# Normed and gathered tokens turned by a two-stage DMA path, the freed PSUM bank given to logits and ranks, weights of a tile's own expert not gathered again, and the order of SP's transfers

## Chip, cores and metric

One Trainium2 chip, 8 cores, one program on all of them. Each batch row of 8192 tokens belongs to two cores; a core owns 4096 of them and reads the other 4096 as well. The time is the device time of the slowest core in microseconds (us), the median of the runs shown. Engines: PE (TensorE), DVE (VectorE), ACT (ScalarE), POOL (GpSimd), SP (SyncE).

## What is computed

Input x is 4 x 8192 tokens of 1024 numbers. Shortened:

```python
xn = layernorm(x)
# attention, linear: 16 heads of 64
h = layer_norm(xn, g1, b1)
q, k, v = elu(h @ Wq) + 1, elu(h @ Wk) + 1, h @ Wv
kv, ksum = sum_n k[n] v[n]^T, sum_n k[n]                # over all 8192 tokens of the row
y1 = xn + ((q @ kv) / (q . ksum + eps)) @ Wproj + bproj
s = y1 + fc2(gelu(fc1(layer_norm(y1, g2, b2))))         # hidden 4096
# experts, on xn
shared = (silu(xn @ Wg_s) * (xn @ Wu_s)) @ Wd_s         # 2 x 512
w, e = top2(softmax(xn @ router)); w = w / sum(w)       # 16 experts, width 256
routed = sum_k w_k * (silu(xn @ Wg[e_k]) * (xn @ Wu[e_k])) @ Wd[e_k]
out = x + s * silu(shared + routed)
```

## The kernel before

The program of each engine is written out by hand, with semaphores; an engine works in the order of its own list. Four stages follow each other on PE.

**Attention pass, 46 to 602 us.** A loop over NA = 64 tiles of 128 tokens (NO = 32 own, then the other half's). Per tile i: SP loads `xA` (f32, four buffers; the load of i+4 goes out when `norm(i)` is done, line 336) and stores the own normed tile to `xn_dr` (338). DVE computes statistics and norms to `xtok` (`norm`, 762). PE turns the tile so that features lie on the partitions: eight 128x128 transposes into PSUM bank 4 (`tr`, record line 436). ACT copies the bank into `xnT` (own tiles, kept for the next stages) or `xoT` (two buffers; `tev`, 1159). Then PE makes keys (16 matmuls of 512 columns, banks 0 and 1, line 443), values (16, banks 2 and 3, 443), and adds the products of the tile before into the accumulator, banks 5 to 7 (`acc`, 469). On DVE `u1` (765) empties the key banks and `kf` (775) finishes the keys; ACT computes the exponential (`kexp`) and copies the values (`vev`). In the loop DVE does norm(i+1), u1(i), statistics(i+2), kf(i), and then what `routing(i)` has for this tile.

Routing lies inside this pass. After the values of tile LG_AT = 31 PE computes the router's logits of all 32 own tiles in one piece (256 matmuls of 16 columns, bank 0, line 431). DVE's `routing(i)` spreads softmax, top 2 and weights over the next tiles; after tile RT_AT = 38 PE makes ranks and totals (a triangular and a ones matrix by the 512 picks, banks 0 and 1), which `route_ranks` copies. Then come the tile table (`route_tiles`), the weight rows of each tile (`route_widx`: expert of tile s times 128 plus the partition, in `widx`), and from ID_AT = 43 on, four a tile, 64 one-hot matmuls (bank 7) that yield the token list `tidS`. The picks, sorted by expert and padded to whole tiles, fill up to NJ = 79 tiles. In the background POOL's queue (queue 0) copies the routed experts' weights from f32 to bf16 in 16 transfers, `wt_dr<-wr` (1337), one for every three norms.

**Routed stage, 602 to 1287 us.** `walk_m` sets the same order on every engine: 79 steps (`m_step(s)`, one tile of one expert) between 96 units of the shared expert (64 gate/up, 32 down; `units_before`, 90). For step s POOL gathers 128 token rows (`load_xs`, 1360, three buffers `xsR`) and 128 rows of weights, 1.5 MB (`load_w`, 1352, three buffers `wt`). PE turns step s+1 (`r_tr`, eight transposes, bank 0; DVE's `r_evict`, 1002, copies them to `xsT`), turns the hidden rows of s-1 (558), then gate/up of s (565) and down of s-1 (534). SP stores the results, `ys_dr` (348) and `sh_dr` (343). POOL also scales `xnT` by the tokens' deviations (1369), and loads `kvp` (the projection weights) and `wq_b`. `m_fold` multiplies the kv block into the projection from step 40 on.

**Query stage, 1287 to 1570 us.** Per tile query, denominator and projection; SP loads `xnB` (363), stores y1 (385) and h2 (387), and after h2(7) issues the first transposing load `h2T<-h_dr` (`load_h2`, 374), four tiles in one transfer.

**MLP, 1570 to 2457 us.** For 8 groups of four tiles fc1 (708), GELU on ACT, fc2 (725), and the combination with the experts' output. `load_h2` brings the next group.

The functions:

## Time and profile before

| what | value |
|---|---|
| median of 3 runs | 2478.2 us (2470.72 to 2480.0) |
| the profiled execution, its own time | 2458.41 us |
| its span, slowest core | 2456.9 us (cores: 2432.7 to 2456.9) |
| PE busy | 2269.2 us, 92% |
| PE weight loads | 1081.3 us, 44% |
| DVE busy | 1074.7 us, 44% |
| ACT busy | 832.4 us, 34% |
| POOL busy | 462.8 us, 19% |
| queue 0 (POOL's DMAs) | 218.42 MB, 36.6% of 16 DMA engines |
| queue 1 (SP's DMAs) | 173.28 MB, 21.5% |

The chain that ended last is PE for 80% of the span, DMA for 10% (7% of it `xsR<-xn_dr,tidS`, the token gather), DVE 3%, issue 4%. The span is the slowest core's, from its first to its last record; the execution's own time has 1.5 us more around it. The clock in the rows is the one granted to TensorE, as a share of 2.4 GHz; 0.5 is the lower level, 1.2 GHz. A queue's percentage is the time of its packets as a share of 16 engines over the stretch asked for.

### The profile page before, as it was taken

The page shows a single profiled execution, that of the slowest core. Times are in us where ns is not written, and L with a number is a line of the kernel's source. Part 1 is how long each engine was busy: PE and PEld are TensorE (multiplying, and loading weights), DVE is VectorE, ACT ScalarE, POOL GpSimd, SP SyncE. Part 2 cuts the span into 40 slices and gives each one's busy share as a digit, 9 for nine tenths or more (in the row PEclk, how much of TensorE's full clock was granted, in tenths as well). Part 3 has the DMA queues.
Part 4 walks back from the last instruction along what each step waited for, and adds up shares of the span by engine and source line. Part 5 has one row for each costly group of instructions (what it writes and reads, how often), then busy time and mean ns, then how long its engine had stood idle before and what let it go on. Part 6 is the DMA issues. An engine that isn't in the chain of part 4 may idle for free.

```text
span 2456.9 us, 35681 instructions; the slowest of 8 cores (2432.7 to 2456.9 us)
## 1 busy us (share of the span) xinstructions
PE 2269.2 (92%) x11808; PEld 1081.3 (44%) x12039; DVE 1074.7 (44%) x1750; ACT 832.4 (34%) x1311; POOL 462.8 (19%) x426
## 2 busy tenths in 40 slices
PE   3999978998798999998887999799999999999998
PEld 1555534554344444444433444344444444444443
DVE  3566657886233222322226777232415051432414
ACT  1555534554122222322215777323131312223130
POOL 0000000001233323332334666101001010101000
PEclk9999989999899999999998999899999999999999
DMA  8799935833887877877895666932314141322312
GB/s 167 129 178 155 178 79 104 152 100 81 241 279 254 290 253 253 268 262 250 260 245 125 189 182 182 236 95 90 112 61 150 39 154 53 119 82 90 114 58 103
DMA packets 133458, 394.00 MB, mean 160 GB/s; under 512 B 45280, under 2 KB 45408, under 8 KB 121376
## 3 DMA queue, kind: packets, MB, share of 16 engines
q0 software_dynamic: 37472, 218.42, 36.6%
q1 hardware_dynamic: 95808, 173.28, 21.5%
q8 instruction: 103, 1.69, 0.3%
q14 instruction: 75, 0.61, 0.1%
HBM read 360.49 MB, written 104.60 MB: 189 GB/s over the span
## 4 chain that ended last, share of the span: by engine, by line
PE 80%; DMA 10%; issue 4%; DVE 3%; POOL 1%; ACT 1%; DVEq 0%; POOLq 0%; ACTq 0%; SPq 0%
PE ps L725 18%; PE ps L708 18%; PE ps L443 17%; PE ps L431 11%; DMA xsR<-xn_dr,tidS 7%; PE ps L565 4%; PE ps L680 4%; PE ps L436 2%; PE ps L534 2%; PE ps L609 2%; DMA wk_b<-wkT 1%; PE ps L469 1%; DMA xnB<-xn_dr 1%; DMA wq_b<-wqT 1%; POOL xnT L1369 1%
## 5 line engine op out<-in xcount | busy, mean ns | idle before, releaser
L708 PE MATMUL ps<-h2T,xnT 128*128 128x512 bf16 x2006 | 443.6, 381 | 9.6 <-ACT gel L1318 7.4
L725 PE MATMUL ps<-fc2q,gel 128*128 128x512 bf16 x2008 | 441.2, 379 | 2.1
L708 PEld LDWEIGHTS ps<-h2T,xnT 128*128 128x128 bf16 x2048 | 200.9, 98 | 251.2 <-issue 11.2
L725 PEld LDWEIGHTS ps<-fc2q,gel 128*128 128x128 bf16 x2048 | 200.4, 98 | 241.6
L1318 ACT ACTIVATE gel<-ps,cf_s 128x512 bf16<-128x512 f32 x256 | 175.6, 687 | 310.0 <-PE ps L708 310.0
L1447 POOL DMA_INDIRECT ygD<-ys_dr,posi x64 | 70.7, 1104 | 787.9 <-DVE tD L1135 737.4
L1141 DVE SCALAR_TENSOR_TENSOR tD<-sD,tD 128x1024 f32<-128x1024 f32 x32 | 39.2, 1226 | 369.0 <-ACT sD L1323 366.0
L1352 POOL DMA_INDIRECT wt<-wt_dr,widx x79 | 74.3, 941 | 426.2 <-PE ps L534 410.7
L1323 ACT ACTIVATE sD<-tD 128x1024 f32<-128x1024 f32 x32 | 33.7, 1054 | 356.4 <-DVE tD L1135 356.4
L565 PE MATMUL ps<-wt,xsT 128*128 128x512 bf16 x605 | 151.8, 395 | 2.0 <-issue 0.6
L1234 ACT ACTIVATE sgR<-ps 128x256 bf16<-128x256 f32 x79 | 30.3, 384 | 355.4 <-PE ps L565 355.4
L771 DVE SCALAR_TENSOR_TENSOR uA<-ps,r_t,bkb 128x1024 f32<-128x1024 f32 x64 | 82.1, 1284 | 140.1 <-PE ps L443 139.9
L1046 DVE TENSOR_TENSOR midC<-siC,ps 128x512 bf16<-128x512 bf16 x64 | 44.0, 688 | 222.9 <-PE ps L431 130.5
L680 PE MATMUL ps<-kvp,fqn 128*128 128x512 bf16 x502 | 123.6, 390 | 9.5 <-DVE y1B L1091 9.0
L431 PE MATMUL ps<-xnT,wsg 128*128 128x512 bf16 x502 | 124.8, 392 | 6.8 <-DVE kvblk L991 6.1
L431 PE MATMUL ps<-xnT,wq_b 128*128 128x512 bf16 x501 | 121.2, 383 | 9.5 <-issue 9.1
L443 PE MATMUL ps<-wv_b,xnT 128*128 128x512 bf16 x496 | 117.2, 385 | 6.7 <-DVE wv_b L960 4.6
L443 PE MATMUL ps<-wk_b,xnT 128*128 128x512 bf16 x498 | 116.1, 383 | 6.9 <-DVE wk_b L952 4.6
L609 PE MATMUL ps<-wsd,midC 128*128 128x512 bf16 x499 | 114.2, 379 | 8.8 <-DVE midC L1046 8.1
L443 PE MATMUL ps<-wk_b,xoT 128*128 128x512 bf16 x503 | 117.5, 385 | 4.9 <-DVE cuA L847 3.2
L431 PE MATMUL ps<-xnT,wsu 128*128 128x512 bf16 x503 | 120.1, 379 | 0.4
L1144 DVE TENSOR_TENSOR sD<-yD,ps 128x1024 f32<-128x1024 f32 x32 | 39.1, 1221 | 179.5 <-PE ps L725 179.5
(178 smaller groups left out, 2964.1 us busy)
## 6 DMA issues: line engine op xcount, KB each, us to landing
xA<-x SPq DMA_DIRECT2D x64, 512.0 KB, 6.8
wt_dr<-wr POOLq DMA_DIRECT2D x16, 1536.0 KB, 20.0
ys_dr<-ysR SPq DMA_DIRECT2D x79, 256.0 KB
y_dr<-y1B SPq DMA_DIRECT2D x32, 512.0 KB, 4.4
yD<-y_dr SPq DMA_DIRECT2D x32, 512.0 KB, 3.5
xD<-x SPq DMA_DIRECT2D x32, 512.0 KB
out<-xD SPq DMA_DIRECT2D x32, 512.0 KB, 2.6
xn_dr<-xtok SPq DMA_DIRECT2D x32, 256.0 KB, 7.2
```

What stands on the lines that cost most here:

```text
L431: last = t.matmul(out, lhs(c), rhs(c), start=c == 0, stop=c == NCH - 1)
L436: last = t.transpose(pbf(bank)[:, c * 128:(c + 1) * 128], src.ap()[:, c * 128:(c + 1) * 128], ident)
L443: last = t.matmul(pf(bank + h), lhs(c), rhs3[:, c, h * 512:(h + 1) * 512], start=c == 0, stop=c == NCH - 1)
L565: last = t.matmul(pf(2), xsT[s % 2].ap()[:, c * 128:(c + 1) * 128], wt[s % 3].ap()[:, c * 512:(c + 1) * 512], start=c == 0, stop=c == NCH - 1)
L609: last = t.matmul(pf(6 + h), midC.ap()[:, f * 512 + k * 128: f * 512 + (k + 1) * 128], wsd3[:, f, h * 512:(h + 1) * 512], start=f == 0, st ...
L680: last = t.matmul(pf(5 + n % 3), _t3(fqn[g % 2].ap(), 512)[:, c, k * 128:(k + 1) * 128], kvp3[:, c, h * 512:(h + 1) * 512], start=c == 0, ...
L708: last = t.matmul(pf(o % 4), fc13[:, c, o * 128:(o + 1) * 128], _t3(h2T.ap(), 512)[:, c, :], start=c == 0, stop=c == NCH - 1)
L725: last = t.matmul(pf(bank + h), gel.ap()[:, o * 512 + k * 128: o * 512 + (k + 1) * 128], fc2q[o // 8].ap()[:, (o % 8) * 1024 + h * 512: (o ...
L771: v.scalar_tensor_tensor(uA.ap(), pf(0, 1024), r1_t.ap()[:, i:i + 1], bkb1.ap(), op0=ALU.mult, op1=ALU.add).then_inc(a_u1, 1)
L1318: s.activation(gel.ap()[:, o * 512:(o + 1) * 512], pf(o % 4), AF.Gelu, bias=cc("f1b", o)).then_inc(d_gl, 1)
L1352: g.indirect_dma_start(out=wt[s % 3].ap(), out_offset=None, in_=wt_dr, in_offset=bass.IndirectOffsetOnAxis(ap=widx.ap()[:, s:s + 1], axis= ...
L1447: g.indirect_dma_start(out=ygD[k].ap(), out_offset=None, in_=ys_dr, in_offset=bass.IndirectOffsetOnAxis(ap=posi.ap()[:, i:i + 1], axis=0)) ...
```

## The change

**Turning.** In the attention pass SP issues a transposing transfer from `xtok` (SBUF) to `xnT` or `xoT` (SBUF) right after the norm, ahead of the x load (`turn`); PE's `tr` and ACT's `tev` go, `xoT` has three buffers, and `keys(i)` waits for the transfer. In the routed stage the same in two steps: POOL gathers a token tile into `xsR` (now two buffers), and SP, when that has landed and gate/up of s-3 is done, turns it into `xsT` (now three), `turn_xs(s+2)` at step s, ahead of the y store. `r_tr` and `r_evict` go.

**Bank 4.** It is free now. The logits of own tile i, eight matmuls, follow the values and `acc` of each tile; ranks, then totals (one tile later), then the one-hot sums go through bank 4 as well. Softmax starts at tile 32 instead of 31, the ranks at 39 instead of 38, the one-hot products at 45 instead of 43. `route_ids` moves from behind the loop into tile 62.

**Norms.** DVE norms tile i+2 at the head of iteration i (before i+1), with the statistics one tile further ahead too. The weight copies go out every 3.5 norms in place of 3.

**Weights.** `route_widx` adds 16 to the expert of tile s where tile s-3 (the same one of the three buffers) has the same expert; the row numbers then lie past 2047, and the gather of the weights has a bounds check at 2047 that leaves such rows out, without an error. The tile uses what stands in the buffer.

**Starts.** The first gathers wait each for what they need (`a_k`, `t_tid`, `a_nm`, `a_v`, `a_u1`) and no longer for the kv block; weights of s = 0 go ahead of its tokens. PE's wait for the kv block moves from ahead of the first shared unit into it.

**SP's order in the query stage.** h2(i-1) is stored behind y1(i), and the first `h2T` comes in four loads of 128 tokens at i = 8 to 11 (`load_h2_first`) instead of one at i = 7.

```diff
-RT_AT = 38
+RT_AT = 39
 FOLD_AT = 40
-ID_AT = 43
+ID_AT = 45
...
-    xoT = [Z.alloc(f"xoT{i}", [128, D], BF16) for i in range(2)]
+    xoT = [Z.alloc(f"xoT{i}", [128, D], BF16) for i in range(3)]
...
-    xsR = [Z.alloc(f"xsR{i}", [128, D], BF16) for i in range(3)]
-    xsT = [Z.alloc(f"xsT{i}", [128, D], BF16) for i in range(2)]
+    xsR = [Z.alloc(f"xsR{i}", [128, D], BF16) for i in range(2)]
+    xsT = [Z.alloc(f"xsT{i}", [128, D], BF16) for i in range(3)]
...
         for i in range(4):
             e.dma_start(out=xA[i].ap(), in_=tok_rows(x_d, i)).then_inc(a_x[i], 16)
+        def turn(i):
+            if i < NO:
+                dst = xnT4[:, i // 4, :, (i % 4) * 128:(i % 4 + 1) * 128]
+            else:
+                dst = _t3(xoT[i % 3].ap(), 128)
+                if i - 3 >= NO:
+                    e.wait_ge(a_v, i - 2)
+            e.dma_start(out=dst, in_=xtok[i % 4].ap(), transpose=True).then_inc(a_tr[i % 4], 16)
         for i in range(NA):
             e.wait_ge(a_nm, i + 1)
+            turn(i)
             if i + 4 < NA:
...
+        def turn_xs(s):
+            e.wait_ge(r_xs[s % 2], 16 * (s // 2 + 1))
+            if s >= 3:
+                e.wait_ge(r_gu, s - 2)
+            e.dma_start(out=_t3(xsT[s % 3].ap(), 128), in_=xsR[s % 2].ap(),
+                        transpose=True).then_inc(r_tr[s % 3], 16)
         def m_step(s):
+            if s + 2 < NJ:
+                turn_xs(s + 2)
             if s >= 2:
                 e.wait_ge(r_ye, s - 1)
                 e.dma_start(out=tok_rows(ys_dr, s - 2),
                             in_=ysR[s % 2].ap()).then_inc(r_yst[s % 2], 16)
+        turn_xs(0)
+        turn_xs(1)
...
+        def load_h2_first(k):
+            if k == 0:
+                for j in range(2):
+                    e.wait_ge(r_yst[j], 16 * ((NJ + 1 - j) // 2))
+            e.wait_ge(b_hst[k], 16)
+            e.dma_start(out=_t3(h2T.ap(), 512)[:, :, k * 128:(k + 1) * 128],
+                        in_=tok_rows(h2_dr, k), transpose=True).then_inc(d_h2q, 16)
+        def store_h2(i):
+            e.wait_ge(b_h2, i + 1)
+            e.dma_start(out=tok_rows(h2_dr, i), in_=h2B[i % 4].ap()).then_inc(b_hst[i % 4], 16)
...
-            e.wait_ge(b_h2, i + 1)
-            e.dma_start(out=tok_rows(h2_dr, i), in_=h2B[i % 4].ap()).then_inc(b_hst[i % 4], 16)
-            if i == 7:
-                load_h2(0)
+            if i:
+                store_h2(i - 1)
+            if 8 <= i < 12:
+                load_h2_first(i - 8)
...
-        def tr(j):
-            t.wait_ge(a_nm, j + 1)
-            if j:
-                t.wait_ge(a_ev, j)
-            transpose8(4, xtok[j % 4]).then_inc(a_tr, 1)
-
-        tr(0)
...
         def keys(i):
-            t.wait_ge(a_ev, i + 1)
+            t.wait_ge(a_tr[i % 4], 16 * (i // 4 + 1))
             if i == 0:
...
             if i:
                 t.wait_ge(a_u1, i)
-            if i == LG_AT + 1:
-                t.wait_ge(t_lgc, 1)
-            if i == RT_AT + 1:
-                t.wait_ge(t_rkc, 1)
...
             if i >= 2:
                 keys(i)
-            if i and i + 1 < NA:
-                tr(i + 1)
...
                 acc(i - 1)
-            if i == LG_AT:
-                t.wait_ge(a_u1, i + 1)
-                t.wait_ge(s_rw, 16)
-                for j in range(NO):
-                    last = mm8(pf(0)[:, j * 16:(j + 1) * 16], lambda c: xnT_a(j, c),
-                               lambda c: rwb.ap()[:, c * 16:(c + 1) * 16])
-                last.then_inc(t_lg, 1)
+            if i < NO:
+                if i == 0:
+                    t.wait_ge(s_rw, 16)
+                mm8(pf(4)[:, i * 16:(i + 1) * 16], lambda c: xnT_a(i, c),
+                    lambda c: rwb.ap()[:, c * 16:(c + 1) * 16]).then_inc(t_lg, 1)
             if i == RT_AT:
-                t.wait_ge(a_u1, i + 1)
+                t.wait_ge(t_lgc, 1)
                 t.wait_ge(t_m, 1)
-                t.matmul(pf(0), ltri, mbA.ap(), start=True, stop=True)
-                t.matmul(pf(1), ones, mbA.ap(), start=True, stop=True).then_inc(t_rk, 1)
+                t.matmul(pf(4), ltri, mbA.ap(), start=True, stop=True).then_inc(t_rk, 1)
+            if i == RT_AT + 1:
+                t.wait_ge(t_rkc, 1)
+                t.matmul(pf(4), ones, mbA.ap(), start=True, stop=True).then_inc(t_rk, 1)
             if ID_AT < i <= ID_AT + 16:
+                if i == ID_AT + 1:
+                    t.wait_ge(t_rkc, 2)
                 for n in range(4 * (i - ID_AT - 1), 4 * (i - ID_AT)):
                     t.wait_ge(t_oh, n + 1)
-                    t.matmul(pf(7)[:, 260:260 + 2 * NS], ohp[n % 4].ap(), ohs[n % 4].ap(),
-                             start=False, stop=False).then_inc(t_idm, 1)
+                    t.matmul(pf(4)[:, 0:2 * NS], ohp[n % 4].ap(), ohs[n % 4].ap(),
+                             start=n == 0, stop=n == 2 * NO - 1).then_inc(t_idm, 1)
...
-        def r_tr(s):
-            t.wait_ge(r_xs[s % 3], 16 * (s // 3 + 1))
-            if s:
-                t.wait_ge(r_te, s)
-            transpose8(0, xsR[s % 3]).then_inc(r_trd, 1)
...
-                t.wait_ge(r_te, s + 1)
+                t.wait_ge(r_tr[s % 3], 16 * (s // 3 + 1))
                 t.wait_ge(r_w[s % 3], 16 * (s // 3 + 1))
...
             if f == 0:
+                if g == 0:
+                    t.wait_ge(a_kvb, 1)
                 t.wait_ge(c_dg, g + 1)
...
+            v.wait_ge(t_lg, NO)
+            v.tensor_copy(lgA.ap(), pf(4)).then_inc(t_lgc, 1)
...
-                                 op0=ALU.mult, op1=ALU.add).then_inc(t_rkc, 1)
-            v.wait_ge(t_rkc, 1)
+            v.tensor_copy(rkA.ap(), pf(4)).then_inc(t_rkc, 1)
+        def route_totals():
+            v.wait_ge(t_rk, 2)
+            v.tensor_copy(ei_of(toA), pf(4).rearrange("p (i e) -> p i e", e=16)).then_inc(t_rkc, 1)
+            v.wait_ge(t_rkc, 2)
+            own.then(v.tensor_tensor_scan(cuA.ap(), cc("seg", 0, 512), toA.ap(), 0.0,
+                                          op0=ALU.mult, op1=ALU.add))
...
-            own.mark(v.tensor_scalar(widx.ap(), sm[:, 320:400], cc("iop"), None, op0=ALU.add))
+            own.then(v.tensor_scalar(sm[:, 320:400], sm[:, 320:400], 15.0, None, op0=ALU.min))
+            own.then(v.tensor_tensor(e80.ap()[:, 0:77], sm[:, 323:400], sm[:, 320:397],
+                                     op=ALU.is_equal))
+            own.then(v.scalar_tensor_tensor(sm[:, 323:400], e80.ap()[:, 0:77], 16.0,
+                                            sm[:, 323:400], op0=ALU.mult, op1=ALU.add))
+            own.mark(v.tensor_scalar(widx.ap(), sm[:, 320:400], 128.0, cc("iop"),
+                                     op0=ALU.mult, op1=ALU.add))
...
+            v.wait_ge(t_idm, 2 * NO)
+            own.then(v.tensor_copy(tidF.ap(), pf(4)[:, NS:2 * NS]))
+            v.scalar_tensor_tensor(tidS.ap(), pf(4)[:, 0:NS], 128.0, tidF.ap(),
                                    op0=ALU.mult, op1=ALU.add).then_inc(t_tid, 1)
...
         for i in range(NA):
-            if i + 1 < NA:
-                norm(i + 1)
+            if i + 2 < NA:
+                norm(i + 2)
             u1(i)
             if i == 1:
                 v_weights()
-            if i + 2 < NA:
-                stats(i + 2)
+            if i + 3 < NA:
+                stats(i + 3)
             kf(i)
-            if i + 2 < NA:
-                v2(i + 2)
+            if i + 3 < NA:
+                v2(i + 3)
...
-        def r_evict(s):
-            v.wait_ge(r_trd, s + 1)
-            if s >= 2:
-                v.wait_ge(r_gu, s - 1)
-            v.tensor_copy(xsT[s % 2].ap(), pbf(0)).then_inc(r_te, 1)
...
-        def tev(j):
-            s.wait_ge(a_tr, j + 1)
-            if j < NO:
-                dst = xnT4[:, j // 4, :, (j % 4) * 128:(j % 4 + 1) * 128]
-            else:
-                dst = xoT[j % 2].ap().rearrange("p (c t) -> p c t", t=128)
-                if j - 2 >= NO:
-                    s.wait_ge(a_v, j - 1)
-            s.activation(dst, pbf(4).rearrange("p (c t) -> p c t", t=128),
-                         AF.Copy).then_inc(a_ev, 1)
...
-            g.wait_ge(a_nm, 3 + 3 * e)
+            g.wait_ge(a_nm, 3 + (7 * e) // 2)
...
         def load_w(s):
             if s >= 3:
                 g.wait_ge(r_d, s - 2)
             g.indirect_dma_start(
                 out=wt[s % 3].ap(), out_offset=None, in_=wt_dr,
-                in_offset=bass.IndirectOffsetOnAxis(ap=widx.ap()[:, s:s + 1], axis=0)
-                ).then_inc(r_w[s % 3], 16)
+                in_offset=bass.IndirectOffsetOnAxis(ap=widx.ap()[:, s:s + 1], axis=0),
+                bounds_check=last_row, oob_is_err=False).then_inc(r_w[s % 3], 16)
...
         def load_xs(s):
-            if s >= 3:
-                g.wait_ge(r_trd, s - 2)
+            if s >= 2:
+                g.wait_ge(r_tr[(s - 2) % 3], 16 * ((s - 2) // 3 + 1))
             g.indirect_dma_start(
-                out=xsR[s % 3].ap(), out_offset=None, in_=xn_dr,
+                out=xsR[s % 2].ap(), out_offset=None, in_=xn_dr,
                 in_offset=bass.IndirectOffsetOnAxis(ap=tidS.ap()[:, s:s + 1], axis=0)
-                ).then_inc(r_xs[s % 3], 16)
...
-        g.wait_ge(a_kvb, 1)
+        g.wait_ge(a_k, NA)
+        load_w(0)
         g.wait_ge(t_tid, 1)
-        for s in range(3):
-            load_xs(s)
-            load_w(s)
+        g.wait_ge(a_nm, NA)
+        load_xs(0)
+        g.wait_ge(a_v, NA)
+        load_w(1)
+        load_xs(1)
+        g.wait_ge(a_u1, NA)
+        load_w(2)
+        load_xs(2)
...
```

PE in the attention pass (an own tile in the steady loop; `xtok` holds the normed tokens, `xnT` the turned ones). Before:

```order
L436 MATMUL ps<-cb_s,xtok_67 128x128 [waits a_nm,a_ev]
L436 MATMUL ps<-cb_s,xtok_67 128x128 x7
L443 MATMUL ps<-wv_b,xnT 128x512 [waits a_vev]
L443 MATMUL ps<-wv_b,xnT 128x512 x15
L469 MATMUL ps<-vS_73,kS_71 128x129 [waits a_ks,a_vev]
L469 MATMUL ps<-vS_73,kS_71 128x129 x7
L443 MATMUL ps<-wk_b,xnT 128x512 [waits a_ev,a_u1]
L443 MATMUL ps<-wk_b,xnT 128x512 x15
```

Of the change:

```order
L475 MATMUL ps<-wk_b,xnT 128x512 [waits a_tr1,a_u1]
L475 MATMUL ps<-wk_b,xnT 128x512 x15
L475 MATMUL ps<-wv_b,xnT 128x512 [waits a_vev]
L475 MATMUL ps<-wv_b,xnT 128x512 x15
L494 MATMUL ps<-vS_73,kS_71 128x129 [waits a_ks,a_vev]
L494 MATMUL ps<-vS_73,kS_71 128x129 x7
L463 MATMUL ps<-rwb,xnT 128x16 x8
L475 MATMUL ps<-wk_b,xnT 128x512 [waits a_tr2,a_u1]
```

The eight transposes ahead of the values are gone, the keys wait for the turn (`a_tr`) instead of ACT's copy, and eight logit matmuls stand behind the accumulation.

SP at the same place (`xtok` to `xn_dr` is the store of the normed tile). Before:

```order
L336 DMA xA_60<-x 128x1024 [waits a_nm]
L338 DMA xn_dr<-xtok_64 128x1024
L336 DMA xA_61<-x 128x1024 [waits a_nm]
L338 DMA xn_dr<-xtok_65 128x1024
L336 DMA xA_62<-x 128x1024 [waits a_nm]
```

Of the change:

```order
L341 DMA_TRANSPOSE xnT<-xtok_64 128x8x128 [waits a_nm]
L347 DMA xA_60<-x 128x1024
L349 DMA xn_dr<-xtok_64 128x1024
L341 DMA_TRANSPOSE xnT<-xtok_65 128x8x128 [waits a_nm]
L347 DMA xA_61<-x 128x1024
L349 DMA xn_dr<-xtok_65 128x1024
```

The turn now goes ahead of the x load and the store on SP's queue, and it is what waits for the norm.

SP in the middle of the routed stage (`ysR` are results of a tile, `shC` those of the shared expert). Before:

```order
L348 DMA ys_dr<-ysR_119 128x1024 [waits r_ye]
L348 DMA ys_dr<-ysR_120 128x1024 [waits r_ye]
L348 DMA ys_dr<-ysR_119 128x1024 [waits r_ye]
L343 DMA sh_dr<-shC_124 128x1024 [waits c_t]
L348 DMA ys_dr<-ysR_120 128x1024 [waits r_ye]
```

Of the change:

```order
L361 DMA_TRANSPOSE xsT_115<-xsR_111 128x8x128 [waits r_xs0,r_gu]
L369 DMA ys_dr<-ysR_120 128x1024 [waits r_ye]
L354 DMA sh_dr<-shC_125 128x1024 [waits c_t]
L361 DMA_TRANSPOSE xsT_113<-xsR_112 128x8x128 [waits r_xs1,r_gu]
L369 DMA ys_dr<-ysR_121 128x1024 [waits r_ye]
L354 DMA sh_dr<-shC_126 128x1024 [waits c_t]
```

Ahead of each y store there is now a turn, which waits for its token gather (`r_xs`) and for gate/up of an earlier step (`r_gu`).

## Rows read from the trace of the kernel before

**Rows 1.** stage windows; columns: window, its length, each engine's busy us (instructions), clock, DMA
```profile
46.00:602.00 556.00, 517.61 (x3316) 270.80 (x3378) 373.60 (x703) 269.43 (x443) 11.09 (x19) 0.97 0.67 127
602.00:1287.00 685.00, 613.00 (x3296) 294.08 (x3362) 200.45 (x401) 164.80 (x246) 225.34 (x224) 0.96 0.80 258
1287.00:1570.00 283.00, 249.78 (x1165) 112.77 (x1187) 194.45 (x338) 185.09 (x325) 149.92 (x107) 0.94 0.68 178
```

**Rows 2.** waits of TensorE: us in total, times, longest
```profile
PE ps L436 <- DMA xsR<-xn_dr,tidS: 39.5, 24, 10.6
PE ps L436 <- DVE xtok L762: 27.4, 7, 18.2
...
PE ps L534 <- DVE hTR L1015: 13.0, 6, 2.5
...
PE ps L443 <- DVE cuA L847: 3.2, 1, 3.2
```

**Rows 3.** timeline of PE, a steady attention tile; start us, busy us, line, operation
```profile
88.40 0.61 PE L436 MATMUL ps<-cb_s,xtok 128*128 128x128 bf16 x8
88.84 3.62 PE L443 MATMUL ps<-wv_b,xnT 128*128 128x512 bf16 x15
...
96.22 0.61 PE L436 MATMUL ps<-cb_s,xtok 128*128 128x128 bf16 x8
```

**Rows 4.** a stretch of the one-hot tiles, columns as in rows 1
```profile
507.00:515.00 8.00, 7.95 (x53) 4.22 (x52) 7.04 (x20) 4.28 (x7) 0.00 (x0) 1.00 0.20 67
```

**Rows 5.** timeline of PE at the logits and after
```profile
303.95 5.11 PE L431 MATMUL ps<-rwb,xnT 128*128 128x16 bf16 x196
...
320.96 5.82 PE L443 MATMUL ps<-wk_b,xoT 128*128 128x512 bf16 x15 [1.32 <-DVE lgA L814]
...
345.54 5.30 PE L443 MATMUL ps<-wv_b,xoT 128*128 128x512 bf16 x16
```

**Rows 6.** the transposing load of h2T, all eight; then queue 1 from 1731.5 to 1738.5
```profile
L374 SPq DMA_TRANSPOSE h2T<-h_dr x8: 3754/3977/6651, 1393.9 to 2284.4; - x8
...
DMA to landing us min/median/max: 6.0/6.0/8.7
...
q1 hardware_dynamic: 4128, 1.05, 69.0%
```

**Rows 7.** DMA from 150 to 300 us; last the landing of all xA loads
```profile
q0 software_dynamic: 400, 9.44, 56.0%
q1 hardware_dynamic: 5829, 15.96, 34.5%
...
wt_dr<-wr POOLq DMA_DIRECT2D x7, 1536.0 KB, 20.2
...
DMA to landing us min/median/max: 3.4/6.8/21.0
```

**Rows 8.** timeline of PE in the routed stage, one step and a unit
```profile
712.04 1.03 PE L534 MATMUL ps<-wt,hTR 128*128 128x512 bf16 x4
712.90 1.89 PE L431 MATMUL ps<-xnT,wsg 128*128 128x512 bf16 x8
...
716.36 0.61 PE L436 MATMUL ps<-cb_s,xsR 128*128 128x128 bf16 x8
...
716.91 1.89 PE L565 MATMUL ps<-wt,xsT 128*128 128x512 bf16 x8
718.64 1.03 PE L534 MATMUL ps<-wt,hTR 128*128 128x512 bf16 x4
```

**Rows 9.** queue 0 from 620 to 1200 us; a token gather in the chain
```profile
q0 software_dynamic: 16223, 126.51, 65.7%
...
682.20 7.58 DMA xsR<-xn_dr,tidS
```

**Rows 10.** end of the query stage: chain of waits, then PE
```profile
1544.47 14.62 DMA xnB<-xn_dr
...
1569.97 5.28 PE L708 MATMUL ps<-h2T,xnT 128*128 128x512 bf16 x12 [7.35 <-ACT gel L1318]
```

81 lines of the change are left out of this document (32 added, 49 removed).

## Prediction

> **What bounds it.** The page's slices show TensorE at 9 tenths nearly throughout, so a gain must come from its work or from its idle and half-clock time. Read the stage windows first for where that is [rows 1]: attention pass (46 to 602 us) 38 us idle, routed stage (602 to 1287) 72 us idle at clock 0.96 with the DMA engines at 0.80 of their time, query stage (to 1570) 33 us idle at 0.94. The rest is the MLP, untouched. The waits then name what was late [rows 2]: gathered tokens 39.5 us, normed tokens 27.4. The PE timeline gives prices. All sums stand against the profiled execution, 2458.4 us. The three timed runs lie higher (median 2478.2, 19.8 above it, 0.8%), so I add the sum to 2478.2. About 0.5% (12 us) is what a measurement of this kernel can tell from no change.
>
> **Attention pass, 64 tiles.** A steady tile takes 7.82 us, from 88.40 to 96.22, and the eight transposes 0.44 of it, to 88.84 [rows 3]. Without them it is 7.38. 62 of them stand in the loop: **-28 us** (ScalarE's copy of them goes too; TensorE waited for it only at the start). In the 16 tiles with one-hot matmuls VectorE is busy 7.04 of 8 us [rows 4], 7.1 of the 8.10 that such a tile takes; that is under the new 7.66, so it does not take over.
>
> Logits: before, 256 narrow matmuls stand in one lump from 303.95 to 320.96, 17.0 us, and the next keys run 5.82 us instead of 3.62, partly at half clock [rows 5]. The first 196 took 5.11 us, 26 ns each. Eight behind each of 32 tiles are 6.7 us, 8 with their edges: 19.2 - 8 = **-11 us**. The logits' own bank (4, freed by the transposes) takes their copy off the keys' path.
>
> Routing: TensorE waited for a norm that stood behind VectorE's routing steps, 27.4 less the 18.2 of the start = 9.2 us, for the ranks 3.2 [rows 2], and lost 1.7 to half clock after one wait (5.30 against 3.62 [rows 5]). Now norms run two tiles ahead, and ranks leave from bank 4. What is late next is `u1`, which frees the key banks, behind the two longest steps in a row: I leave 3 us. **-11 us**.
>
> Ends: keys(1) no longer wait for a copy, and the first gate matmuls of the next stage no longer for the kv block (the block's diagonals, which come behind it, still hold the next ones): **-5 us**.
>
> The price is the DMA. No row shows an SBUF-to-SBUF transpose; nearest is h2T from DRAM, 1 MB: SP held 3.75 to 4.0 us, landed 6.0 us after issue, 4128 packets taking 69% of 16 engines for 7 us = 4.8 us [rows 6]. A turn moves a quarter: ring time 1.2 us. Below that I have no reason for it, so 1.2 is the low end; the high end is the whole transfer's price, 4.8 ring and 4.0 SP. I take 1.2, since the packet count, not the source, made up the time in the row, and about 1.3 for SP, which has 7.38 us per tile and only two issues of 0.4 besides.
>
> What matters is what a turn queues behind. In 150 to 300 us SP's queue takes 34.5% of 150 us for 19.2 tiles (of 7.82 us), 2.7 us a tile, and the weight copies 56.0% for 6.4 copies (one in three tiles), 13.1 us each, in 400 packets, so 3.4 us of an engine per packet [rows 7]. At the new pace one copy falls on 3.5 tiles, 25.8 us, and they ask 13.1 + 3.5 x (2.7 + 1.2) = 26.8 us: full, where it was 0.90. A copy lands 20.2 us after issue, and an x load 6.8 in the middle and 21.0 at most against 3.4 [rows 7]: small packets wait for the large ones. The turn issued one tile (7.4 us) into a copy comes behind it: 20.2 + 2.7 + 1.2 = 24.1, so 16.7 after its norm. Keys two tiles on need it 13.4 after the norm (two tiles less the 1.3 us by which the norm follows the keys before). So 3.3 us late at most; with the part of the 20.2 that is only receipt off, 2.5 us, once per copy: **+40 us** (bounds 0 and 190, the latter with two turns caught). The pass: -28 - 11 - 11 - 5 + 40 = -15.
>
> **Routed stage, 79 steps.** From the rows a unit of the shared expert is 3.46 us, and a step 0.44 transposes, 0.11, 1.73 and 0.86 [rows 8]. TensorE's work is 96 x 3.46 + 79 x 3.14 + 8 (diagonals, fold) = 588; the stage takes 685, so 97 us are waits and half clock. Transposes out: 79 x 0.44 = 35 less, work 553. POOL still gathers tokens two steps ahead behind a weight gather: 7 to 9 us in the chain of waits ([rows 9] has one of 7.58). Before, the transposes of a step needed them one step earlier in TensorE's order; from the end of a down product the old loop is 1.3 issue + 8.5 landing + 3.1 product work = 13 us per 2 steps, 6.5, and more where POOL scales xnT in between, about TensorE's pace: hence the waits. The new loop has a turn more (1.3 SP + 1.2 ring + up to 3 behind gather packets) but spans three steps: 19 / 3 = 6.3, and again more with scaling, against a new pace of 553 / 79 = 7.0. On SP the y store now stands behind the turn's wait for its gather; ysR is needed again 19 us after the down product that starts the loop, the store lands after 16 (1.3 + 8.5 + 1.3, and some 4.5 of its own): covered, narrowly; without that cover ScalarE's eviction and then the down product wait.
> DMA: queue 0 takes 65.7% of 580 us, 381 us, of which 85% by bytes are 68 weight gathers: 4.7 us each [rows 9]. The skip sends row numbers past 2047 where tile s has the expert of tile s-3. Every expert has at least three tiles (8192 picks over 16 experts; by the reference's router 4 or 5 each), so 3 x 16 = 48 are gathered and 31 skipped: per step 0.80 x 8.67 = 6.9 - 31 x 4.7 / 79 + 1.2 = 6.3 us, 0.82 of the new 7.7. Three gathers for a new expert ask some 8 us a step, but three buffers average them.
> Left: VectorE and ScalarE waits of 20 us as now (hTR 13.0 [rows 2] the largest, less for the eviction that went), 8 for the proj load that holds queue 0 (the longest token wait, 10.6 [rows 2], was its), 15 new DMA waits, 13 half clock and edges: 609 against 685: **-76 us** (between 0 and -110).
>
> **Query stage and ends.** SP stored h2(i) before it asked for the next xnB, so in the tail loads went out late into the fc2 transfer: 14.6 us for the last in the chain, and then TensorE waits 7.35 for the GELU of ScalarE, which had its norms to finish [rows 10]. One tile of lag sends each load some 4 us earlier; two of three still meet fc2: **-8 us**. Quarters of h2T move four short holds of SP (the old one 6.65 [rows 6]) into steps with slack: nothing. wq's load behind skipped gathers: **-1**.
>
> **Sum**: -15 - 76 - 8 - 1 = **-100 us**: 2358 beside the profile, **2378 us** as the median.
>
> **Rivals.**
> 1. *All of it is hidden* (0.17): a turn slips in between copies, and routed steps run at TensorE's pace. For: 13.4 us lead against 6.8 median landing [rows 7]. Against: the engines are asked for 26.8 of 25.8 us. It saves 32 of the 40 and 25 more of the routed stage: 2321 us.
> 2. *The routed stage stays at DMA pace* (0.16): gather, then turn, then y store on one SP queue, or the skipped gathers move their bytes all the same (then a step asks 8.1 us). For: 0.80 share and 39.5 us of token waits. Then -20 in place of -76: 2434 us.
> 3. *Slower: turns caught behind the weight copies* (0.12). At `wt_dr<-wr` a copy's packets of 3.4 us hold all 16 engines; a turn has 64 small packets an engine and SP may be held until they move, so the x load and the next turn go out late too and meet the next copy. Price: 12 us for each of 16 copies, half clock included, instead of 2.5: 2378 + 152 = 2530 us. It decides from 8.8 us a copy on (then nothing is gained). For: 21.0 us landings, and a ring at 1.04. Against: the copies were spread from 3 to 3.5 tiles, and two or three free tiles follow each caught one.
> By the Trainium skill ("DMA: Bandwidth & Descriptors", queues, rings and completion order) an engine takes turns between its queues packet by packet; that would give this rival its mechanism, and the landings above agree.
> 4. *Slower: a turn costs what the whole h2T load costs* (0.05), 4.8 us of ring and 4.0 of SP: 3.5 tiles then ask 13.1 + 3.5 x 7.5 = 39 us, 11.3 a tile, and a routed step 6.9 - 1.8 + 4.8 = 9.9: 3 us more for each of 52 tiles, 1.2 more for each of 79 steps, less the 14 of ends, query stage and wq: +237, about 2715 us.
> The Trainium skill ("VectorE: DVE Perf Modes", the three transpose paths) puts a 128x128 turn at 1309 ns by DMA and 390 ns by TensorE, a rule against this change; by it a turn of eight blocks would be 10.5 us and its time past this rival's, while the h2T row has 32 blocks in 6.0 us and the PE rows eight in 0.44.
>
> **How the numbers follow.** Forecast 0.50 (its own range 2345 to 2412), rivals 0.17, 0.16, 0.12, 0.05. Faster by over 0.5%: 0.50 + 0.17 + 0.14 = 0.81; within: 0.04 (edges of 2 and 3); slower: 0.10 + 0.05 = 0.15. The range 2310 to 2446 takes in the first three cases.
>
> **What would show it.** A steady attention tile of 7.4 us where no copy runs; one PE wait of about 2.5 us on a DMA transpose after each `wt_dr` issue (0 for rival 1, over 8 for 3); SP holding about 1.3 us per turn (4 or more: rival 4); the attention pass about 15 us shorter, the routed stage 609 us; queue 0 there some 146 us of engine time lighter (if not, the skip does nothing); no PE wait over 3 us at the ranks; MLP unchanged at 887. I am wrong if the routed stage stays above 650, or if PE waits for transposes in the attention pass exceed 100 us.

## The result, and the profile after

The changed kernel takes 2504.04 us (median) beside 2471.89 us for the kernel before in the same runs; the ratio is 1.0112, 95% interval 1.0093 to 1.0132. It is slower by 1.1%, where the prediction said 2378 us and gave slower a chance of 0.15. Disturbed runs are left out of the ratios and ranges.

Stage windows of the changed kernel's slowest core (core 2), columns as in [rows 1], cut where the stages end here:

```profile
46.00:617.00 571.00, 495.20 (x2828) 244.59 (x2886) 364.71 (x682) 205.15 (x376) 13.96 (x22) 0.95 0.85 153
617.00:1341.00 724.00, 595.23 (x2666) 261.59 (x2719) 153.66 (x337) 159.62 (x245) 226.68 (x221) 0.92 0.75 205
1341.00:1607.00 266.00, 243.66 (x1140) 110.20 (x1161) 183.18 (x334) 179.46 (x316) 145.94 (x105) 0.95 0.68 177
```

In the routed stage TensorE has 630 fewer instructions but nearly the same busy time (595 against 613 in [rows 1]), since its clock fell from 0.96 to 0.92, and the stage grew from 685 to 724 us. One core is not enough here: where turns are late differs by core. So this table takes the mean of all eight cores of one profiled execution. "Attention" is the time of the pass's last value products from the start, "routed" runs from the first to the last gate/up product of the experts, "query" from there to the first fc1 product, "MLP" is from there to the end. The 21 to 24 us between the end of the pass and the first gate/up product stand in no column. Waits are TensorE's, except the last column; those for turns in the attention pass are counted from 80 us on, behind the start. Kernels e1 to e10 are the experiments below.

| kernel | attention | routed | query | MLP | span | waits for turns, attention | all waits, routed | of these for tokens | ScalarE's wait for y stores |
|---|---|---|---|---|---|---|---|---|---|
| before | 592.6 | 656.0 | 274.4 | 899.6 | 2446.3 | 0 | 62.0 | 39.9 | 0 |
| changed | 588.4 | 701.6 | 263.8 | 897.8 | 2473.0 | 34.0 | 117.7 | 39.9 | 220.8 |
| e1 store ahead of turn | 606.9 | 667.1 | 261.7 | 898.4 | 2455.8 | 48.5 | 93.0 | 71.5 | 4.5 |
| e2 routed turned by TensorE | 593.4 | 636.5 | 266.2 | 897.7 | 2417.4 | 35.7 | 46.1 | 22.1 | 0 |
| e3 no skip | 601.1 | 781.8 | 261.2 | 896.9 | 2562.7 | 42.7 | 180.8 | 76.8 | 347.5 |
| e4 before, skip only | 595.2 | 640.4 | 267.2 | 899.6 | 2425.8 | 0 | 49.9 | 26.0 | 0 |
| e5 y store by ScalarE | 592.8 | 704.3 | 262.0 | 897.2 | 2477.7 | 36.2 | 126.7 | 103.7 | 0 |
| e6 e5, tokens ahead | 585.4 | 717.6 | 270.9 | 897.3 | 2492.6 | 31.5 | 137.9 | 58.4 | 0 |
| e7 e2, tokens ahead, quarters | 578.5 | 621.3 | 265.5 | 897.9 | 2387.2 | 27.7 | 34.3 | 2.2 | 1.7 |
| e8 before, skip, tokens ahead, h2 order | 593.4 | 627.7 | 266.9 | 896.9 | 2408.6 | 0 | 34.8 | 3.3 | 0.8 |
| e9 four experts | 565.7 | 626.1 | 262.6 | 897.6 | 2373.5 | 13.6 | 60.9 | 12.2 | 74.0 |
| e10 e7 again | 586.6 | 621.4 | 265.7 | 897.0 | 2394.4 | 34.2 | 34.3 | 2.2 | 1.9 |

The attention pass of one and the same kernel came out at 578.5 (e7) and 586.6 (e10), so a few us there tell nothing.

The loss is in one place: the routed stage, +45.6 us where -76 was forecast. TensorE's waits there rose by 55.7 us, the transposes that went saved 35, and the rest (some 25) is half clock after waits: busy time fell only from 593 to 582 us on the mean of the cores, not by the 35.

DMA queues of the whole span, from the page of the changed kernel; before it was 218.42 MB and 36.6% on queue 0 and 173.28 MB and 21.5% on queue 1:

```profile
q1 hardware_dynamic: 246912, 210.79, 32.7%
q0 software_dynamic: 37472, 169.67, 29.1%
```

The skip does what it says: 48.75 MB less, 31 gathers of 1.5 MB. Queue 0 takes 729 us of 16 engines instead of 899. But queue 1 takes 819 instead of 528: 291 us more, with 64 + 79 = 143 turns, is 2.0 us for each, not 1.2. (What other transfers take longer beside the turns is in this figure.)

Waits of the changed kernel, core 2, in the attention pass (first two) and in the routed stage; columns as in [rows 2]:

```profile
PE ps L475 <- DMA xoT<-xtok: 50.7, 9, 23.0
PE ps L475 <- DMA xnT<-xtok: 16.8, 3, 13.2
...
ACT ysR L1243 <- DMA ys_dr<-ysR: 209.8, 32, 18.1
DVE midC L1061 <- ACT siC L1257: 150.3, 17, 19.1
...
POOL xsR L1365 <- DMA xsT<-xsR: 86.1, 19, 12.7
PE ps L621 <- DVE midC L1061: 51.0, 8, 17.1
...
PE ps L575 <- DMA xsT<-xsR: 29.3, 11, 6.0
PE ps L554 <- DVE hTR L1034: 29.3, 10, 5.1
```

Read from the bottom up, TensorE waits for a turn directly for only 29.3 us. It waits 51.0 us for `midC`, which VectorE could not make for lack of `siC` from ScalarE; and ScalarE had `siC` in its list behind `ysR`, for which it stood 209.8 us, waiting for a y store to leave its buffer. A piece of the timeline shows the chain at work; columns as in [rows 3], other engines' rows are those of their own:

```profile
803.75 4.67 SPq L361 DMA_TRANSPOSE xsT<-xsR  x1
808.41 3.57 PE L575 MATMUL ps<-wt,xsT 128*128 128x512 bf16 x8 [6.00 <-DMA xsT<-xsR]
808.51 0.83 SPq L369 DMA_DIRECT2D ys_dr<-ysR  x1
808.92 0.97 POOL L1365 DMA_INDIRECT xsR<-xn_dr,tidS  x1 [6.43 <-DMA xsT<-xsR]
810.71 1.02 ACT L1243 ACTIVATE ysR<-ps 128x1024 bf16<-128x1024 f32 x1 [12.81 <-DMA ys_dr<-ysR]
811.63 0.59 ACT L1257 ACTIVATE siC<-ps 128x512 bf16<-128x512 f32 x1
...
812.39 0.69 DVE L1061 TENSOR_TENSOR midC<-siC,ps 128x512 bf16<-128x512 bf16 x1 [13.90 <-ACT siC L1257]
...
816.06 1.87 PE L554 MATMUL ps<-wt,hTR 128*128 128x512 bf16 x4 [4.07 <-DVE hTR L1034]
```

SP is held 4.67 us in issuing a turn, the y store behind it goes out at 808.51, ScalarE comes free after 12.81 us, VectorE after 13.90, and TensorE, which had waited 6.00 for the turn, waits 4.07 more and runs its next products at half clock (3.57 for 1.89).

In the attention pass the steady tile is what was forecast: 7.38 us in the other half, 7.58 in the own one with its logits (keys at 153.81 and 161.39 on core 0). What is new is seen here, core 2:

```profile
311.43 3.61 PE L475 MATMUL ps<-wk_b,xoT 128*128 128x512 bf16 x16
...
312.75 29.10 SPq L341 DMA_TRANSPOSE xoT<-xtok  x1
...
341.90 4.47 SPq L347 DMA_DIRECT2D xA<-x  x1
341.94 3.57 PE L475 MATMUL ps<-wk_b,xoT 128*128 128x512 bf16 x8 [22.98 <-DMA xoT<-xtok]
```

A weight copy was issued at 305.61. SP is held 29.10 us in one turn; the x load behind it leaves at 341.90; TensorE waits 22.98 us. On core 0 each copy holds one turn for 4.5 to 11 us, and TensorE mostly does not notice. What it does notice is the load of the shared expert's weights (`wsg`, `wsu`), which follows the last copy; core 0:

```profile
467.75 0.52 POOL L1340 DMA_DIRECT2D wt_dr<-wr  x1 [22.43 <-DVE xtok L772]
468.26 0.93 POOL L1344 DMA_DIRECT2D wsg<-wsg  x1
469.19 0.90 POOL L1345 DMA_DIRECT2D wsu<-wsu  x1
...
482.66 12.56 SPq L341 DMA_TRANSPOSE xoT<-xtok  x1
...
499.04 5.48 PE L475 MATMUL ps<-wk_b,xoT 128*128 128x512 bf16 x16 [12.06 <-DMA xoT<-xtok]
```

On seven of the eight cores TensorE waits 11.0 to 13.0 us for a turn in this place.

### The profile page after: what moved, and what is told of

Same layout as the page of the kernel before. It is cut to its first block, busy times and chain, and to the rows that moved or that the text cites. A ratio compares the mean times of both kernels' runs of the same rounds, so it can differ in the third digit from the quotient of the medians.

```text
span 2505.8 us, 33071 instructions; the slowest of 8 cores (2439.8 to 2505.8 us)
## 1 busy us (share of the span) xinstructions
PE 2230.4 (89%) x10680; PEld 1022.0 (41%) x10895; DVE 1014.1 (40%) x1673; ACT 763.3 (30%) x1247; POOL 466.9 (19%) x426
## 3 DMA queue, kind: packets, MB, share of 16 engines
q0 software_dynamic: 37472, 169.67, 29.1%
## 4 chain that ended last, share of the span: by engine, by line
PE 69%; DMA 19%; issue 5%; DVE 4%; SPq 1%; POOL 1%; ACT 1%; DVEq 0%; ACTq 0%; POOLq 0%
PE ps L735 18%; PE ps L718 17%; PE ps L475 13%; PE ps L463 9%; DMA ys_dr<-ysR 5%; DMA xoT<-xtok 5%; PE ps L691 3%; DMA xsR<-xn_dr,tidS 3%; PE ps L621 3%; PE ps L575 3%; DMA xnT<-xtok 3%; PE ps L554 2%; DMA xsT<-xsR 1%; DMA wq_b<-wqT 1%; PE ps L494 1%
## 5 line engine op out<-in xcount | busy, mean ns | idle before, releaser
L575 PE MATMUL ps<-wt,xsT 128*128 128x512 bf16 x617 | 153.9, 391 | 30.3 <-DMA xsT<-xsR 29.3
L621 PE MATMUL ps<-wsd,midC 128*128 128x512 bf16 x502 | 123.5, 399 | 51.6 <-DVE midC L1061 51.0
L475 PE MATMUL ps<-wk_b,xoT 128*128 128x512 bf16 x501 | 123.6, 401 | 51.4 <-DMA xoT<-xtok 50.7
L1243 ACT ACTIVATE ysR<-ps 128x1024 bf16<-128x1024 f32 x79 | 80.8, 1023 | 253.3 <-DMA ys_dr<-ysR 216.0
L1195 ACT ACTIVATE eA<-uA,cf_s 128x1024 bf16<-128x1024 f32 x64 | 73.5, 1148 | 275.0 <-DVE uA L781 275.0
L463 PE MATMUL ps<-xnT,wsg 128*128 128x512 bf16 x505 | 132.5, 407 | 3.6 <-ACT siC L1257 3.0
```

The lines of the kernel that those rows point to most:

```text
L463: last = t.matmul(out, lhs(c), rhs(c), start=c == 0, stop=c == NCH - 1)
L475: last = t.matmul(pf(bank + h), lhs(c), rhs3[:, c, h * 512:(h + 1) * 512], start=c == 0, stop=c == NCH - 1)
L575: last = t.matmul(pf(2), xsT[s % 3].ap()[:, c * 128:(c + 1) * 128], wt[s % 3].ap()[:, c * 512:(c + 1) * 512], start=c == 0, stop=c == NCH - 1)
L621: last = t.matmul(pf(6 + h), midC.ap()[:, f * 512 + k * 128: f * 512 + (k + 1) * 128], wsd3[:, f, h * 512:(h + 1) * 512], start=f == 0, st ...
L1195: s.activation(eA.ap(), uA.ap(), AF.Exp, bias=cc("neg1")).then_inc(a_e, 1)
L1243: s.activation(ysR[n % 2].ap(), pf(4, 1024), AF.Copy).then_inc(r_ye, 1)
```

## The experiments

Each was built from the changed kernel or the one before, and its stages stand in the table above.

**e1, the y store ahead of the turn.**

```diff
-            if s + 2 < NJ:
-                turn_xs(s + 2)
             if s >= 2:
                 e.wait_ge(r_ye, s - 1)
                 e.dma_start(out=tok_rows(ys_dr, s - 2), ...
+            if s + 2 < NJ:
+                turn_xs(s + 2)
```

> Theory (order on SP): in the routed stage the y store stands behind the turn, and the turn behind the landing of its token gather; ScalarE, which needs the y buffer two steps later, then stands still and with it the SiLU of the shared expert. With the store ahead of the turn, ScalarE's wait for y stores falls from 216 us to under 40, TensorE's wait for midC from 51 to under 10, the routed stage (first to last gate/up of the experts, 702 us on the mean of the cores) to 645 or less, and the time to about 2440 us, 0.985 of the kernel before. Rival (the turn itself is too slow in this ring, whatever stands behind it): the stage stays above 690 us, the waits for xsT grow, the time stays at 1.01 of before.

Ratio 1.0042 (1.0005 to 1.0079). ScalarE's wait fell from 220.8 to 4.5 us and the one for `midC` from 33.9 to 8.2, as the theory said; the stage fell by 34.5 us only, to 667, since the waits for turned tokens rose from 39.9 to 71.5. So the store's place on SP matters: putting it first gave back 34.5 of the 65 us that e2, below, gives back. The time stayed far from the 0.985 that was expected.

**e2, the routed stage turned by TensorE again** (`r_tr` and `r_evict` back, three `xsR`, two `xsT`; so the gathers have their third buffer again too).

> Routed stage turned by TensorE again as before (three xsR, two xsT, VectorE copies), all else as changed, the skip of weights too. Theory: the loss lies in this stage's turns alone; the stage falls from 702 to 640 us or less (before: 656, now without half of its waits for token gathers), the time to 2435 us, 0.985 of before. Rival (the loss comes from the attention pass or from the skip): the time stays within 15 us of the changed kernel's.

Ratio 0.9959 (0.9919 to 0.9999): the stage took 636.5 us, 65 less than with turns by DMA and 20 less than before. The attention pass ended at 593.4, as before within its spread. The theory holds for the stage, turns and buffer count together; the time came out 1% higher than expected, as the attention pass varies from core to core (568.8 to 612.8) and the slowest core sets the time.

**e3, without the skip.**

```diff
-            own.then(v.scalar_tensor_tensor(sm[:, 323:400], e80.ap()[:, 0:77], 16.0,
+            own.then(v.scalar_tensor_tensor(sm[:, 323:400], e80.ap()[:, 0:77], 0.0,
```

> All weights gathered again (16 replaced by 0 in the row numbers), all else as changed. If the order on SP bounds the routed stage, the bytes of queue 0 matter little: 0 to 15 us slower than the changed kernel. If the engines' time bounds it, 48.8 MB more at 4.7 us of 16 engines for each of 31 gathers (146 us of ring time) make it slower by 40 us or more.

Ratio 1.0514 (1.0472 to 1.0555), 4.0% above the changed kernel: the stage took 781.8 us, 80 more, for 146 us more of the engines' time. With turns by DMA the stage follows the engines' time, at about half its size.

**e4, the kernel before with the skip only** (the new lines of `route_widx` and the bounds check).

> The kernel before with nothing but the skip. Theory: TensorE's wait for token gathers (39.5 us) falls by half or more, since 31 of 79 weight gathers no longer stand ahead of them in queue 0; the stage 656 to about 630 us, ratio 0.988 (0.98 to 0.995). Rival (a skipped gather takes its place in the queue all the same, or the waits are latency): ratio 1.00 within 0.003.

The stage fell from 656.0 to 640.4 and the token waits from 39.9 to 26.0; the mean span fell by 20.5 us (0.992). Its few runs gave no ratio. Beside e3 this is telling: the same 31 gathers are worth 16 us where TensorE turns, and 80 where the DMA does. A thing that was not expected: the query stage fell from 274.4 to 267.2 with nothing changed in it. Waits of TensorE there, core 3, of the kernel before and of e4:

```profile
PE ps L431 <- DVE wq_b L1070: 9.1, 1, 9.1
PE ps L431 <- DMA wq_b<-wqT: 8.0, 1, 8.0
```

```profile
PE ps L431 <- DVE wq_b L1074: 4.6, 1, 4.6
...
PE ps L431 <- DMA wq_b<-wqT: 1.2, 1, 1.2
```

The load of `wq_b` no longer stands behind gathers. On the mean of the cores these two waits fell from 14.2 to 6.5 us, about the whole of the change in the stage.

**e5, the y store issued by ScalarE itself.**

```diff
             s.activation(ysR[n % 2].ap(), pf(4, 1024), AF.Copy).then_inc(r_ye, 1)
+            s.wait_ge(r_ye, n + 1)
+            s.dma_start(out=tok_rows(ys_dr, n),
+                        in_=ysR[n % 2].ap()).then_inc(r_yst[n % 2], 16)
```

> The changed kernel, but ScalarE issues the y store itself behind its eviction, so that on SP a turn stands behind nothing but the shared expert's stores and no y store stands behind a turn. With the store ahead of the turn (the run before) ScalarE's waits were gone but TensorE waited 71.5 us for xsT on the mean of the cores. If that was the turn's place on SP, the waits for xsT fall to 40 us or less with ScalarE's wait still under 20, and the stage from 667 to 640 us. If it is the loop of gather, landing and turn itself, they stay at 60 us or more and the stage at 655 to 670.

(SP's y stores go.) 2508.97 us, beside 2474.66 of the kernel before on the same chip. The stage came out outside both ranges that were expected, and the theory that SP's order alone is the cause falls here. ScalarE waits for no y store any more and the turn stands behind none, yet the stage took 704.3 us, as long as the changed kernel's, and TensorE waits 103.7 us for turns. The one wait had been covering the other. Waits of TensorE in the stage, core 0 of e5:

```profile
PE ps L568 <- DMA xsT<-xsR: 122.4, 20, 22.2
PE ps L547 <- DVE hTR L1027: 8.2, 5, 2.3
PE ps L614 <- DVE midC L1054: 7.1, 7, 1.0
```

**e6, as e5, with tokens asked for ahead of weights.**

```diff
+        load_xs(3)
         for s in range(3, NJ):
...
-            load_xs(s)
+            if s + 1 < NJ:
+                load_xs(s + 1)
             load_w(s)
```

> As the run before (e5), and POOL asks for the tokens of tile s+1 ahead of the weights of tile s, so that they don't stand behind load_w's wait for the down product. If that place in POOL's list makes the tokens late: waits for xsT under 15 us, stage 615 us or less. If the loop over the two xsR buffers binds (turn landed, gather issued 1.0, landed 7.0, turn landed 5.9, together 14 us for two steps of 7.0), no change beyond 10 us against e5.

2527.8 us. Token waits fell from 103.7 to 58.4, but TensorE now waits 59.9 us for weights (4.9 before), and the stage got no shorter (717.6). Whatever is asked for first takes its time from what is asked for next, and the engines are busy for 92% of the time in this stage (mean of the cores, 700 to 1200 us). That speaks for the engines' time as what is short here. It does not rule out the other theory, the loop over two `xsR` buffers, which had the stage stay within 10 us of e5.

**e7 and e10, e2 with tokens ahead of weights and the weight copies in 64 quarters.**

```diff
-        for e in range(16):
-            g.wait_ge(a_nm, 3 + (7 * e) // 2)
+        for e in range(64):
+            g.wait_ge(a_nm, 3 + (7 * e) // 8)
...
-        g.wait_ge(s_wt, 16 * 16)
+        g.wait_ge(s_wt, 64 * 16)
```

> e2 (routed stage turned by TensorE) with two edits that lie in different stages. Routed stage: tokens of s+1 asked for ahead of the weights of s; the waits for tokens fall from 22 to under 8 us and the stage from 636.5 to 620 or less. Attention pass: the 16 weight copies come in 64 quarters, one every 0.9 norms. If turns are late because one copy's packets of about 3.4 us fill every engine for 13 us, SP's holds of 4 to 30 us by a turn go, the waits for turns fall from 36 to under 12 us and the pass ends near 565 us instead of 593. If the sum of the asked time (1.04 of the pass) is the cause, the waits stay above 25 us and only spread out. Time near 2400 us, 0.97 of the kernel before, or 0.985 if only the routed part holds.

Token waits 22.1 to 2.2, stage 636.5 to 621.3: close to what was expected. With TensorE turning, the order of POOL's list is worth 15 us; in e6, with the DMA turning, it was worth nothing. In the attention pass the waits for turns fell to 27.7 only (34.2 when the same kernel ran again, e10), and more of them fell into the own half (16.1 us, where e2 has 6.3). DMA from 150 to 300 us on core 3, columns as in [rows 7]:

```profile
q1 hardware_dynamic: 22958, 18.15, 66.2%
q0 software_dynamic: 624, 7.47, 39.4%
```

That is 105.6% of the engines, with x load, store, turn and copies (packets overlap in the records, so it can pass 100%). The waits stayed above 25 us, as expected if it is the sum that is asked and not the size of a copy. But the sum did not stay as it was: from 150 to 300 us a turn takes 3.1 us of the engines on the mean of the cores, with 13 packets of over 1 us, where the changed kernel has 2.1 us and 6 packets. Smaller copies made the turns dearer.

> The kernel of e7 once more (routed stage turned by TensorE, tokens a step ahead, 64 quarter copies, attention pass turned by DMA), now in five rounds for an interval: single runs of 2400 and 2409 us against 2473 speak for 0.972 (0.968 to 0.978), against 0.980 for the version without any turn by DMA.

Ratio 0.9744 (0.9672 to 0.9816), the lowest ratio here, but with a wide spread over the cores (2361.1 to 2426.5), and its interval overlaps that of e8, next, which turns nothing by DMA in these stages. So a gain from the turns of the attention pass is not shown.

**e8, the kernel before with the skip, tokens ahead, and the h2 order.**

> The kernel before (all turns by TensorE) with three pieces: the skip, tokens one step ahead of the weights on POOL, and the changed order of h2 and h2T on SP. Attention pass as before (592.6 us on the mean of the cores). Routed stage: 640 us (skip alone) less the 26 us of token waits, 618. Query stage: 274 to 264 if the h2 order alone made the 10 us seen there, 267 as in the run with the skip alone if it did not. Time near 2435 us, 0.985 of before.

Ratio 0.9799 (0.9772 to 0.9826). It beats both kernels with no turn of normed or gathered tokens by DMA. The routed stage took 627.7 us; the query stage 266.9, as in e4 (267.2), so the new order of h2 gave nothing that shows. The routed stage did not reach the 618 that was expected.

**e9, four experts' weights only.**

```diff
-        for e in range(16):
+        for e in range(4):
...
-            own.then(v.tensor_scalar(sm[:, 320:400], sm[:, 320:400], 15.0, None, op0=ALU.min))
+            own.then(v.tensor_scalar(sm[:, 320:400], sm[:, 320:400], 3.0, None, op0=ALU.min))
...
-                out=wt[s % 3].ap(), out_offset=None, in_=wt_dr,
+                out=wt[s % 3].ap(), out_offset=None, in_=wt_dr[0:512, :],
```

> The changed kernel with the weights of four routed experts only: 4 weight copies instead of 16 in the attention pass, and 12 gathers instead of 48 in the routed stage (tiles of expert 4 and above take expert 3's weights, so that part of the result is left out); all turns, stores and token gathers stay. Moving the y store away from SP took ScalarE's wait away and left the stage at 704 us, so two theories are left. Engines' time: a turn takes 1.7 to 2.9 us of 16 engines and slows the token gathers beside it; without 36 gathers of 4.7 us (169 us of ring time) the waits for xsT and weights go under 20 us and the stage from 702 to 620 or less (what is left is the y store behind the turn). Latency of the loop (gather landed, SP, turn landed): the stage stays above 660 us. Attention pass: with copies only in the first 14 tiles the waits for turns after 150 us vanish and it ends near 555 us instead of 588 to 601; if it ends above 575, turns are slow by themselves.

(The wait for the copies and the last row of the bounds check are set to match; tiles of the other experts are computed with the weights of expert 3.) 2400.16 us, beside 2461.05 to 2486.47 of the kernel before on the same chip. The stage fell from 701.6 to 626.1 us and the waits for turned tokens to 12.2, with every turn, store and token gather in place. So gather, landing and turn one behind the other do not by themselves take too long; they do so beside the traffic of the weights. With e3 there are two steps in the same direction: 31 gathers more (146 us of the engines) gave +80 us, 36 fewer (169 us) gave -75.5. Both also change how many weight gathers a token gather stands behind in queue 0; only e6 changed that order with the DMA turning, and it brought nothing. The y store behind the turn is still there: ScalarE waits 74.0 us for it and TensorE 28.3 for `midC`. The attention pass ended at 565.7, with 13.6 us of waits for turns; less these it is 552, as expected. DMA from 150 to 300 us, core 0 of e9, where no copy runs:

```profile
q1 hardware_dynamic: 27117, 21.24, 58.5%
...
xnT<-xtok SPq DMA_TRANSPOSE x17, 3.1
```

A turn lands in 3.1 us there. In the changed kernel it takes 9.8 us on core 2 in the same window. 9.2 of the 13.6 us fall between keys of tile 44 and of tile 48: in e9 the loads of `wsg` and `wsu` come there, at 402 us on core 0.

## Why the prediction was wrong, step by step

**The step that failed** is the routed stage's demand on the DMA engines, "per step 0.80 x 8.67 = 6.9 - 31 x 4.7 / 79 + 1.2 = 6.3 us, 0.82 of the new 7.7". The 6.9 and the skip were right. The 1.2 for a turn was not, and neither was the idea that 0.82 on average leaves the waits alone. On core 0 from 700 to 1200 us (shares of queues 0 and 1, steps by the count of y stores or turns): before 79.0% over 60 steps, 6.6 us a step; changed 80.1% over 57, 7.0; e1 88.1% over 60, 7.3; e2 62.2% over 61, 5.1; e9 51.2% over 67, 3.8. Against e2 a turn is worth 1.9 to 2.2 us. TensorE's new pace was to be 7.0 us a step: the engines ask as much, so each burst (a new expert's three gathers) becomes a wait. Here the forecast's sentence "three buffers average them" was at fault as well: the kernel before lives with 79% because tokens and y stores are all that has to be on time, while a step with a turn has to get through a busy ring twice.

In the forecast's sum this is the term "15 new DMA waits". It let waits and half clock fall from 97 to 56 us; they rose by 81 (55.7 of waits, some 25 of half clock). With the 35 us of transposes gone that is +45.6 in place of -76. The prediction's own sign of being wrong, a routed stage above 650 us, came about.

Mean of the eight cores, 700 to 1200 us:

| kernel | engines' share | their time per step, us | pace, us per step |
|---|---|---|---|
| before | 79% | 6.6 | 8.3 |
| changed | 79% | 7.1 | 9.0 |
| e1 | 87% | 7.4 | 8.5 |
| e5 | 86% | 7.7 | 9.0 |
| e6 | 92% | 8.5 | 9.3 |
| e3 | 93% | 9.1 | 9.8 |
| e2 | 61% | 4.9 | 8.1 |

In e6 and e3 the engines' time nearly is the pace. In the changed kernel a fifth of it is unused, so there it is not a full ring that holds the stage, but the chain of gather, turn and y store, each slowed by the others' packets.

**The y store** was named in the prediction, "covered, narrowly", and was not covered: ScalarE waited 220.8 us. Put ahead of the turn (e1) it gave back 34.5 us of the stage; taken off SP altogether (e5) it gave back none. The loop was costed with 3 us for a turn behind gather packets and a y store that lands in 4.5; in the chain of waits y stores take 5 to 19 us.

**Attention pass**: forecast -28, -11, -11, -5 and +40, in sum -15; it came out at -4, and over six kernels with this pass the mean is 594.7, that is +2. From keys of one tile to keys of another, mean of the eight cores:

| keys of tile | before | changed | e9 |
|---|---|---|---|
| start to 4 | 86.0 | 90.5 | 90.6 |
| 4 to 31 | 211.2 | 211.1 | 209.9 |
| 31 to 44 | 135.7 | 107.7 | 98.5 |
| 44 to 48 | 32.4 | 38.8 | 45.6 |
| 48 to 56 | 64.8 | 79.7 | 61.2 |
| 56 to 63 | 55.9 | 53.9 | 53.3 |

Transposes, logits and routing were right: where no turn is late, tiles 31 to 44 take 98.5 us (e9), 37 less than before, of which 6 are transposes; 0.20 us more in each of the 31 own tiles before takes 6 back, so logits and routing gave some 25 where 22 was said. The start was wrong in sign: tiles 0 to 4 took 4.5 us more, since on four of the eight cores `keys(1)` or a neighbour waits 13 to 21 us for a turn (13.2 on core 2). SP is held 13 to 19 us in two turns there, beside the loads of wk and wv and the first weight copy. With that copy in quarters (e7) the waits are 2 to 6 us and tiles 0 to 4 take 85.4.

Waits for turns behind the start were 34.0 us (forecast 40), and that they are near is luck. They do not come as 2.5 us after each copy: most copies cost nothing, and a few turns cost up to 23 us. The largest piece is one that the forecast left out, the loads of the shared weights behind the last copy. They hold turns for 9 to 14 us from 483 us on, and tiles 48 to 56 take 79.7 us, 15 more than before where 3.5 less was due. In e9 the same loads come between tiles 44 and 48, and there the loss is too, 13 us more than before.

**Query stage**: forecast -8 from the order of h2 and -1 from wq. The stage gave -10.6, but for another reason: TensorE's two waits for `wq_b` were 14.2 us before, 6.5 with the skip alone (e4, stage -7.2) and 4.1 in the changed kernel, and the order gave nothing measurable (e8 against e4). So nearly all of it is the earlier wq. The number was near by luck and the reason wrong. The **MLP** was unchanged, as said.

**The rivals.** Rival 2 (the stage at DMA pace, one SP queue) named the right place and, with gather, turn and y store on one SP queue, the right chain, but kept the stage 20 us below before. Its second reason, that a skip moves its bytes all the same, is excluded. Rival 3, the one forecast as slower, is seen in the trace (SP held, the x load and next turn late) yet at 34 us in all, not 12 us a copy. Rival 4's price of 4.8 us per turn is excluded as a mean: 1.5 to 3.3 on the mean of the cores (3.3 from 150 to 300 us of e10). The sign of the result came from the stage in which the forecast saw its largest gain.

Of the transposes the Trainium skill ("VectorE: DVE Perf Modes", the three transpose paths) puts the DMA's above TensorE's. Eight blocks land in 3.1 us here without contention and cost the engines 1.5, well under eight times its 1309 ns; beside the weight copies they land in 9.8. But its order of the two paths was the right one in this kernel, as e2 shows: 65 us for the routed stage.

**What stays open.** Why e1 (one queue for stores and turns, 667 us) is 37 us better than e5 (two queues, 704) is not settled. The same transfers take 0.3 us more of the engines per step in e5, some 24 us over 79 steps, and turns are dearer (below); why they are is not shown. How much of e2's 65 us is the third `xsR` buffer that comes back with it is open too: in the changed kernel POOL waits 86.1 us for a turn before it can gather the next tokens, and no run has turns by DMA with three such buffers.
